# Perceiver block on one core: second keys turned one context batch earlier, self-attention's softmax and projection in one block, norms inside their stages' blocks

**Profiler page.** How to read it: one execution, slowest core, us unless ns; L and a number is a source line. 1 busy time by engine, 2 the same in 40 slices (tenths; PEclk the granted TensorE clock), 3 DMA queues, 4 the chain that set the end, 5 groups by cost and what they waited for, 6 DMA issues and landing times. The chain is left out here.

```text
span 1136.9 us, 27454 instructions
## 1 busy us (share of the span) xinstructions
PE 931.2 (82%) x10896; PEld 655.7 (58%) x10896; DVE 738.7 (65%) x1872; ACT 455.2 (40%) x1009; POOL 362.1 (32%) x273
## 2 busy tenths in 40 slices
PE   3936697888689799995499999859967799985898
PEld 2724365555345577773399999745425565542675
DVE  7879896988797599996423223374423488954542
ACT  2979485743338465331022222230002277850100
POOL 0000429999452789880200000000000455600000
PEclk9977797999889799997699999969988899988899
DMA  6743523122055856620254554234543558501000
GB/s 233 237 183 133 129 66 79 32 57 43 6 112 132 136 70 87 79 46 1 73 152 138 158 146 142 81 102 133 148 131 145 211 200 309 163 2 37 1 1 18
DMA packets 134083, 123.77 MB, mean 109 GB/s; under 512 B 30521, under 2 KB 108153, under 8 KB 132434
## 3 DMA queue, kind: packets, MB, share of 16 engines
q1 hardware_dynamic: 133266, 117.92, 38.1%
q10 hardware_dynamic: 704, 4.28, 0.9%
HBM read 109.84 MB, written 12.32 MB: 107 GB/s over the span
## 5 line engine op out<-in xcount | busy, mean ns | idle before, releaser
L608 POOL TENSOR_TENSOR stage_diff<-win_ext,win_F 128x960 f16<-128x960 f32 x88 | 165.5, 1883 | 45.5 <-DVE stage_hi L763 41.2
L1105 ACT ACTIVATE attend_prob<-attend_centred 124x480 f32<-124x480 f32 x88 | 52.2, 594 | 130.5 <-DVE attend_centred L1148 130.5
L1349 DVE TENSOR_SCALAR attn_qT<-proj_qp,attn_bq,attn_gq 128x256 f32 x32 | 17.4, 544 | 122.6 <-ACT attn_sq L1328 122.6
L1017 POOL TENSOR_TENSOR attend_pnorm<-attend_prob,attend_inv 124x480 f32<-124x480 f32 x88 | 86.7, 986 | 21.4 <-DVE attend_inv L1161 21.1
L1141 DVE TENSOR_REDUCE attend_top<-attend_score 124x32 f32<-124x480 f32 x88 | 55.8, 634 | 37.0 <-PE attend_score L1051 36.8
L1079 PE MATMUL attend_outp<-stage_FX,stage_WX 128*64 128x240 f32 (+3 forms) x352 | 74.2, 387 | 0.0
L794 PE MATMUL order_ordered<-stage_hi,stage_lo 128*32 128x512 bf16 x528 | 51.8, 409 | 25.4 <-DVE stage_hi L763 23.2
L1063 PE MATMUL attend_prob_t<-core_ident,attend_pnorm 124*128 124x124 f32 x344 | 57.3, 290 | 14.0 <-POOL attend_pnorm L1017 14.0
L1092 PEld LDWEIGHTS attend_outp<-attend_probT,stage_vT 64*32 64x32 f32 (+1 forms) x2752 | 45.5, 122 | 36.7 <-ACT attend_probT L1112 24.6
L1051 PEld LDWEIGHTS attend_score<-stage_hi,stage_diff 128*60 128x60 f16 x1376 | 49.1, 113 | 28.4 <-issue 22.4
L1301 PE MATMUL proj_qp<-core_xnT,attn_wq 128*128 128x256 f32 x256 | 63.6, 392 | 2.0 <-DMA attn_wv<-in_Wv_dram 2.0
(11 more groups left out here) (346 smaller groups left out, 2217.4 us busy)
## 6 DMA issues: line engine op xcount, KB each, us to landing
binary_base<-in_fmean_dram SPq DMA_DIRECT2D x8, 1344.0 KB, 8.9
cross_raw<-in_fw_dram SPq DMA_DIRECT2D x24, 448.0 KB, 6.8
sort_ctxT<-in_ctxT_dram SPq DMA_DIRECT2D x8, 1024.0 KB, 6.8
attn_wq<-in_Wq_dram SPq DMA_DIRECT2D x32, 256.0 KB, 2.9
attn_wk<-in_Wk_dram SPq DMA_DIRECT2D x32, 256.0 KB, 3.2
attn_wv<-in_Wv_dram SPq DMA_DIRECT2D x32, 256.0 KB, 3.7
att_wo<-in_Wo_dram SPq DMA_DIRECT2D x32, 256.0 KB, 2.6
stage_vT<-scratch_values SPq DMA_DIRECT2D x64, 120.0 KB, 5.6
```

The lines of the kernel that those rows point to most:

```text
L608: return nc.gpsimd.tensor_tensor(out[:, :, 0:size], spread, f.unsqueeze(3).to_broadcast([P, QB, size, WIN]), ALU.subtract)
L1017: nc.gpsimd.tensor_tensor(pnorm[g % 2][:, 0:n, 0:K].rearrange("p r (h w) -> p r h w", w=SPAN), prob[g % 3][:, 0:n * HEADS].rearrange("p (r ...
L1105: nc.scalar.activation(prob[g % 3][:, 0:n], centred[g % 2][:, 0:n], ACT.Exp, scale=INV).then_inc(exp_done, 1)
```

**Timings so far.**

| | before |
|---|---|
| median of 3 runs (lowest to highest) | 1142.31 us (1137.79 to 1148.99) |
| the profiled execution: time, span | 1138.91 us, 1136.9 us |
| granted TensorE clock, mean | 0.91 |
| busy share: PE, DVE, ACT, POOL | 82%, 65%, 40%, 32% |

**Computes.**

```python
x = x + graph_attention(norm(x), first 3 columns of ctx)   # sorts 512 points four ways, windows of 10
h = norm(x)                                                # self-attention, 32 heads of 128
q, k, v = rms_norm(h @ Wq + bq, gq), rms_norm(h @ Wk + bk, gk), h @ Wv + bv
x = x + concat(softmax(q k^T / sqrt(128)) v) @ Wo + bo
x = x + lowrank_ffn(norm(x))                               # silu gate, rank 128
x = x + cross_attention(norm(x), ctx)                      # 32 query heads, 8 kv heads of 16
x = x + state_space(norm(x))                               # S4 kernel, as a Toeplitz product
x = x + binary_ffn(norm(x))                                # weights base + mean|d| * sign(d), width 1792
```

**Modification.** Three parts. In the sort, `turn_keys(1)` moves ahead of context batch 5 on PE. In self-attention `att2` and `att3` become one block: sections run tile 0 and tile 1 of the first 16 heads, then of the second 16; mixing and projecting go by quarters of 4 heads (eight of them), with mixing ahead by the table `MIXES_AHEAD`; Wo's first loads move ahead of the scores; the state kernel's loads wait for the scores, its `transform` stands ahead of the last head, and its PSUM tiles lie in the scores' banks. And the five norms become a class `Norm`, whose instructions stand at the head of their stage's queues; PE then waits until both tiles are copied (`taken`) instead of meeting the other engines. In the binary FFN the norm stands between the sums' reduction and the mean, and ACT copies both tiles.

```diff
-                context.multiply_others(pe, 2, B - 2)
+                context.multiply_others(pe, 2, LATE_KEYS + 2)
                 turn_keys(1)
-                context.multiply_others(pe, B - 2, B)
+                context.multiply_others(pe, LATE_KEYS + 2, B)
...
+    def vector(self, dve):
+        self.rows(dve)
+        self.take(dve, self.nc.vector.tensor_copy, 0)
...
+    def tensor(self, pe):
+        self.turn(pe)
+        pe.wait_ge(self.taken, RT)
...
+        SECTIONS = tuple((t, half) for half in range(2) for t in range(RT))
+        MIXES_AHEAD = ((0, 1), (2, 3), (), (4, 5), (6, 7), (), (), ())
...
+                    sp.wait_ge(score_made, len(SECTIONS))
+                    kernel.load(sp)
...
+                    def mix(quarter):
+
+                        for t in range(RT):
+                            i = quarter * RT + t
+                            for by in placed:
+                                pe.wait_ge(by, quarter // (QUARTERS // 2) * RT + t + 1)
+                            if i < 2:
+                                pe.wait_ge(rms_ready, 1)
+                            else:
+                                pe.wait_ge(taken, i - 1)
...
+                    def project(quarter):
+
+                        pe.wait_ge(taken, (quarter + 1) * RT)
...
+                            if h == QH - 1:
+                                kernel.transform(pe)
...
-        phase_layernorm(nc, T, "ln5")
         phase_binary_ffn(nc, T, weights)
```

More of the change, by code:

```diff
@@ L95, in sem @@
         return handle
[L98 to L144, removed]
@@ L1284, in phase_self_attention @@
             vP = [ph.ps(f"vp{u}", [P, RT, HD]) for u in range(2)]
+            norm = Norm(nc, ph, T, "norm", [ph.ps(f"turned{t}", [P, KC * P]) for t in range(RT)])
             with nc.Block() as block:
@@ L1391, in _ @@
+                    for quarter in range(QUARTERS):
+                        for ahead in MIXES_AHEAD[quarter]:
+                            mix(ahead)
+                        if quarter == 3:
+                            pe.wait_ge(centred, len(SECTIONS))
+                            kernel.multiply_b(pe)
+                        if quarter == QUARTERS - 2:
+                            kernel.multiply_resolvent(pe)
+                        project(quarter)
                 @block.vector
@@ L1420, in normalise, with take, place @@
                         vec.transpose(flipped[:, r, :], att[:, r, :]).then_inc(turned, 1)
[L1422 to L1428, removed]
+                    def take(first, end):
+                        for i in range(first, end):
+                            quarter, t = i // RT, i % RT
+                            hs = slice(quarter * HB, (quarter + 1) * HB)
+                            dve.wait_ge(mixed, i + 1)
+                            vec.tensor_tensor(oT[:, hs, t * P:(t + 1) * P], mixP[i % 2][:],
+                                              bv[:, hs].unsqueeze(2).to_broadcast([P, HB, P]), ALU.add).then_inc(taken, 1)
+                    shift(0)
+                    shift(1)
+                    normalise(0)
+                    shift(2)
+                    normalise(1)
+                    shift(3)
+                    take(0, 2 * RT)
+                    normalise(2)
+                    normalise(3)
+                    take(2 * RT, QUARTERS * RT)
+                    ogo = Steps(dve, ostep)
+                    dve.wait_ge(bo_in, 16)
+                    ogo(vec.tensor_tensor(T["x"][:], T["x"][:], bo[:].unsqueeze(1).to_broadcast([P, RT, N]), ALU.add))
+                    kernel.combine(dve)
+                    kernel.keep_row(dve)
+                    dve.wait_ge(wo_used, QH)
+                    for t in range(RT):
+                        ogo(vec.tensor_tensor(T["x"][:, t, :], outP[t][:], T["x"][:, t, :], ALU.add))
+                def place(eng, copy, i, who):
                     eng.wait_ge(turned, i + 1)
-                    r = slice(i * HH, (i + 1) * HH)
-                    for d in range(QB)[share]:
+                    r = section(i)
+                    for d in range(QB)[SHARES[who]]:
                         dd = slice(d * C, (d + 1) * C)
-                        copy(attT[dd, r, d, :], flipped[dd, r, :])
+                        ins = copy(attT[dd, r, d, :], flipped[dd, r, :])
+                    ins.then_inc(placed[who], 1)
                 @block.gpsimd
@@ L1522, with exponent @@
+                    def exponent(i):
+                        act.wait_ge(centred, i + 1)
+                        a = att[:, section(i), :]
+                        nc.scalar.activation(a, a, ACT.Exp).then_inc(exp_done, 1)
+                    exponent(0)
+                    for i in range(1, 4):
+                        exponent(i)
+                        place(act, nc.scalar.copy, i - 1, 1)
+                    place(act, nc.scalar.copy, 3, 1)
+                    kernel.step_size(act)
 FF, RANK = 1376, 128
@@ L1559, in phase_lowrank_ffn, with _ @@
         oP = [s.ps(f"op{t}", [P, N]) for t in range(RT)]
+        norm = Norm(nc, s, T, "norm", [s.ps(f"turned{t}", [P, KC * P]) for t in range(RT)])
         with nc.Block() as block:
+            @block.sync
+            def _(sp):
+                load(sp)
             @block.tensor
             def _(pe):
+                norm.tensor(pe)
                 pe.wait_ge(u1_in, 16)
@@ L2064, in load, with _ @@
             sp.dma_start(dvec[:], bass.AP(D["s4D"].tensor, 0, [[0, P], [1, 1]])).then_inc(loaded, 16)
-        phase_layernorm(nc, T, "ln4", load)
         yP = [s.ps(f"y{t}", [P, N]) for t in range(RT)]
         y_made, go_s = s.sem("ym"), s.sem("go")
+        norm = Norm(nc, s, T, "norm", [s.ps(f"turned{t}", [P, KC * P]) for t in range(RT)])
         with nc.Block() as block:
+            @block.sync
+            def _(sp):
+                load(sp)
+            @block.scalar
+            def _(act):
+                norm.scalar(act)
             @block.tensor
             def _(pe):
+                norm.tensor(pe)
                 pe.wait_ge(loaded, 32)
@@ L2108, in phase_binary_ffn @@
         S2 = weights.sign[:, 2, :].rearrange("p (c f) -> p c f", c=FIC)
+        norm = Norm(nc, s, T, "norm", [s.ps(f"turned{t}", [P, KC * P]) for t in range(RT)], range(RT))
         with nc.Block() as block:
```

197 lines of the change are left out of this document (109 added, 88 removed).

**Estimate beforehand.** No engine was busy throughout: ACT and DVE bound the sort, PE the attention, whatever came last the norms. Terms summed to 16.4 off 1138.9, so 1122.5, or 1125.9 from the median; 1124 was taken, range 1112 to 1134.

**Effect.** New time over old: 0.9886, so faster.

| | before | after |
|---|---|---|
| median, runs | 1140.05 us, 4 | 1126.89 us, 4 |
| lowest to highest | 1136.80 to 1148.99 | 1120.85 to 1127.81 |
| ratio, 95% interval | | 0.9886, 0.9841 to 0.9930 |
| ratio, measured again (6 runs) | | 0.9895, 0.9862 to 0.9928 |
| profiled span | 1136.9 us | 1125.1 us |

All numbers without a unit are us. The change gains 13.2 by the medians and 11.8 by the two spans, where the prediction had 16.4 from the profiled execution. The next table cuts the spans by the starts of the same rows in both timelines; the last column is the prediction's term for the stretch. An addition is that of a stage's product to `x`, not that of a bias; what lies between the stretches, 13.0 before and 13.1 after, is left out.

The account below looks back on a forecast made before the run.

Parts of the forecast that it names:

- first rival: First norm: the memset stops the norm from its small operations on, loss 3.8 instead of 2.4, time 1125.5; chance 0.20.
- seven terms: Gains summed over sort, attention and five norms: 7.1 + 6.0 - 2.4 + 1.4 + 1.3 + 0 + 3.0 = 16.4.
- Part A: Sort, second keys turned earlier: waits of DVE and ACT go, 7.1 gained, ends 5.9 and 8.1.
- it falls into the 3.12 in which PE waited: Sort, ahead of batch 5: the turn of 0.27 adds nothing on PE, which waited 3.12 for ACT there.
- third rival: Sort: earlier key DMAs collide with loads of context batches 6 and 7, gain only 1.5, time 1129.6; chance 0.10.
- Part B: Self-attention in one block, mixing begun earlier: 6.0 gained, ends 2 and 9.
- new wait for VectorE: Attention, ahead of the resolvent: PE waits 1.4 for DVE's combining, ends 0 and 3.
- longer fetch of instructions: Attention scores: Wo's loads on the queues lengthen PE's wait for instructions, priced at 0.5, ends 0 and 2.
- second rival: Attention: its gain is only the lower end, 2, time 1128; chance 0.12.
- the clock in the projection: Attention projection, cut into eight pieces: PE granted 0.50 through it, 55 more, about 1178; chance 0.04.
- Part C, first norm: First norm: xn waits for the memset's end, 3.4 later, 1.1 to spare: 2.4 lost, ends 0 and 3.8.
- Part C, the rest: Second to fifth norms, one engine meeting less each: gains 1.4 (ends 0 and 2.07), 1.3, 0 and 3.0.

Follow-up runs that it names:

- split memset: The changed kernel with POOL's attT memset cut into 16 memsets of a sixteenth each, still at the block's start: 1119.46 us, one run.

**Why the prediction was right, and where not.**

The direction, the range and the place of each gain were right; the forecast of 16.4 gained was too high by 3.2 against the medians. With the first rival's price for the first norm the sum would have been 15.0, and the same seven terms measured 14.7. That the forecast of 1124 came within 3 of 1126.89 is partly luck: the other terms err in both directions by up to 0.7, and unchanged stretches differ between executions by more than that. By its own steps:

- **Part A, 7.1.** Measured 6.78 in the trace (7.5 over all profiles) and 6.0 alone in time. The step "it falls into the 3.12 in which PE waited" holds: 2.42 of waiting for the keys, the turn's 0.30 and 0.40 of waiting for ACT are 3.12 again. The third rival, a collision with the context batches, did not come: the late batch came 5.8 earlier.
- **Part B, 6.0.** Measured 5.40. The new wait for VectorE was 1.69 (1.4 forecast). The longer fetch of instructions was priced at 0.5 and costs 1.0 in the mean of thirteen profiles, and 1.08 in this pair: the mis-sized term here. The second rival's 2 and the clock in the projection did not come.
- **Part C, first norm, -2.4.** This is the step that failed: the forecast put the pause at `xn`, because only 512-wide operations were seen stopped, and the run showed the 128x2 one stopped for 5.02. The first rival's price, 3.8, was measured: 3.77. The Trainium skill's rule (SBUF — State Buffer, Who interferes with whom) makes no exception for size, and the trace sides with it. The split memset agrees with its other half, that the lock lasts for one instruction: at most 0.39 more for a place, beside pieces of 0.52.
- **Part C, the rest, 1.4 + 1.3 + 0 + 3.0 = 5.7.** Measured 2.09 + 1.34 - 0.47 + 3.37 = 6.3. In the second norm the low-rank weights' small loads did not come late for `ffn_pp` (PE waits for ACT's copy there), so the upper end was right.
- **What was left out.** The stretches without a change were set to 0 and came to -2.9 in this pair of profiles (-2.62, 0.70, 2.69, -2.44, -0.86, -0.37). Two profiles of one kernel differ by as much, so a forecast to 1 us was not to be had; the terms in the trace sum to 14.7, the spans differ by 11.8 and the medians by 13.2.

Not settled: why the granted clock rises sooner in the low-rank body in six of eight profiles with the new attention (23.5 to 24.4; the other two took 26.7 and 27.1) and in none of the five with the old one (25.0 to 26.4). No run set that apart from what precedes it.

**What to carry to other kernels.**

When a block's end is taken away, look at what else could not start before it: a GpSimd memset that was fenced off came to lie beside the VectorE work on the path and gave back more than one norm had gained. Delay such a memset until the path is past it, or cut it into pieces, whose length then bounds the wait. And before a few microseconds are put down to a change, profile the same program twice: here one stretch of unchanged code differed by up to 9 us between executions, more than half of it by the clock that was granted.

**What the runs showed of the hardware that was not expected.**

- A VectorE `tensor_scalar` of 128x2 elements took 5.02 us beside one GpSimd memset of 6.92, and 0.48 beside memsets of a sixteenth; batch-norm statistics on 512 columns took 0.69 beside either and alone, and a small tensor_tensor 0.16 beside the sixteenths and alone.
- DMAs in flight lengthen PE's pauses for instructions in a stretch of 512 small matmuls: 1.24 to 1.59 us for the first pause without them, 1.71 to 2.61 with them. The packet with the instructions lands later by as much (0.92 to 1.47 behind the first score, against 1.86 to 2.26).
- The granted clock fell to 0.50 at 406 and 454 us in one execution and not in another of the same code up to there, with PE busy for the whole 3.00 in both. In the first PE had idled for 2.19 and 2.76 shortly before, in the other for 0.70 and 1.66 at most; but the changed kernel idled for 2.11 at 406 too, and its clock did not fall there.
